# Mask products over 128 output lanes in place of two of 64, in a fused attention and expert kernel

### Which function is being tuned?

```python
q = apply_rope((x @ Wq).reshape(B, T, 2 * H, HD), cos, sin)
k = apply_rope((x @ Wk).reshape(B, T, 2 * KVH, HD), cos, sin)
...
def causal_attn(q, k, v, scale):
    mask = jnp.tril(jnp.ones((T, T), dtype=bool))
    s = jnp.einsum('bthd,bshd->bhts', q, k) * scale
    s = jnp.where(mask[None, None], s, jnp.finfo(s.dtype).min)
    p = jax.nn.softmax(s, axis=-1)
    return jnp.einsum('bhts,bshd->bthd', p, v)
...
attn = attn1 - lambda_full * attn2
```

### What was edited?

The identity behind the mask is stored twice side by side, so that its weights are 32 rows by 128 columns, and one product writes all 128 lanes of the bank. The loop over the two halves of the lanes goes. The table `bits` grows from 6 to 7 blocks of 128 columns. Per unit pair with both kinds of unit there are 8 mask products in place of 16 (four in place of eight for each kind). The streamed table and the columns of the bank that are written stay the same.

```diff
-        bits = sb("bits", [P, 6, P], BF16)
+        bits = sb("bits", [P, 7, P], BF16)
         ident_b = bits[:, 0, :]
-        unit_h = bits[:, 1, :].rearrange("p (h m) -> p h m", h=2)
-        mask_h, turned_h = (bits[:, 2 + 2 * i:4 + 2 * i, :].rearrange("p h (n t) -> p h n t", n=2) for i in range(2))
+        unit_h = bits[:, 1:3, :]
+        mask_h, turned_h = (bits[:, 3 + 2 * i:5 + 2 * i, :].rearrange("p h (n t) -> p h n t", n=2) for i in range(2))
...
             def mask(bk, lo, h, wide, table, first, step, cols, start):
 
-                for c in range(2):
-                    pe.matmul(bk[L * c:L * c + L, :].rearrange("p (n t) -> p n t", t=L)[:, first:first + step * (wide - 1) + 1:step, cols],
-                              unit_h[lo:lo + L // 2, h, :], table[lo:lo + L // 2, h, 0:wide, cols],
-                              start=start, stop=True, skip_group_check=not start)
+                blocks = slice(first, first + step * (wide - 1) + 1, step)
+                pe.matmul(bk[:, :].rearrange("p (n t) -> p n t", t=L)[:, blocks, cols],
+                          unit_h[lo:lo + L // 2, h, :], table[lo:lo + L // 2, h, 0:wide, cols],
+                          start=start, stop=True, skip_group_check=not start)
...
-    unit = (row[:, :, 0] == np.arange(L)).astype(f).reshape(P, 1, P)
+    unit = np.tile((row[:, :, 0] == np.arange(L)).astype(f), (1, 1, 2))
```

### Where does the old version spend its time?

How to read it: one execution, slowest core, us unless ns; L and a number is a source line. 1 busy time by engine, 2 the same in 40 slices (tenths; PEclk the granted TensorE clock), 3 DMA queues, 4 the chain that set the end, 5 groups by cost and what they waited for, 6 DMA issues and landing times.

```text
span 617.1 us, 30829 instructions
## 1 busy us (share of the span) xinstructions
PE 567.1 (92%) x12925; PEld 341.6 (55%) x12925; DVE 502.8 (81%) x1249; ACT 428.1 (69%) x900; POOL 338.2 (55%) x575
## 2 busy tenths in 40 slices
PE   5499999999999999999999999999999898999982
PEld 1245454455554554455455545545555687999972
DVE  4477898998998999899989989999965888766652
ACT  4004788988888898888789888988988444344431
POOL 5322033772677397647738773742755237555674
PEclk9555899999999999999999999999999998999997
DMA  4604313321432341134133313312106664555670
GB/s 114 171 14 109 95 35 92 94 60 35 114 87 58 92 112 49 51 85 119 41 84 96 88 49 86 100 36 61 39 10 215 192 221 146 187 185 193 200 239 21
DMA packets 44083, 62.85 MB, mean 102 GB/s; under 512 B 13436, under 2 KB 35196, under 8 KB 43800
## 3 DMA queue, kind: packets, MB, share of 16 engines
q1 hardware_dynamic: 38888, 54.31, 30.5%
q0 software_dynamic: 2416, 5.08, 2.3%
q10 hardware_dynamic: 2640, 1.48, 0.9%
HBM read 42.79 MB, written 21.65 MB: 104 GB/s over the span
## 4 chain that ended last, share of the span: by engine, by line
PE 48%; DVE 21%; POOL 15%; issue 6%; DMA 5%; ACT 2%; SPq 0%; POOLq 0%; DVEq 0%; ACTq 0%
DVE mr L1378 14%; PE bank L741 10%; PE bank L877 8%; PE bank L674 7%; PE bank L656 6%; PE bank L892 4%; POOL x_all L1216 3%; PE bank L752 3%; PE bank L758 2%; PE bank L794 1%; PE bank L784 1%; PE bank L693 1%; POOL dif L1162 1%; POOL rstd L1213 1%; PE bank L803 1%
## 5 line engine op out<-in xcount | busy, mean ns | idle before, releaser
L1378 DVE TENSOR_REDUCE mr<-bank 128x8 f32<-128x512 f32 x576 | 363.2, 681 | 45.9 <-PE bank L674 43.4
L948 ACT ACTIVATE work<-bank 128x512 f32<-128x512 f32 x576 | 313.5, 599 | 56.1 <-PE bank L693 49.9
L741 PE MATMUL bank<-work,v_aug 128*32 128x256 f32 (+6 forms) x2560 | 172.5, 369 | 0.0
L674 PE MATMUL bank<-kd,qd 24*64 24x192 bf16 (+7 forms) x2048 | 171.7, 296 | 0.0
L693 PE MATMUL bank<-qd,kd 27*64 27x320 bf16 (+7 forms) x2048 | 160.9, 286 | 0.0
L656 PEld LDWEIGHTS bank<-bits 32*64 32x64 bf16 x4608 | 79.4, 105 | 143.2 <-DVE mr L1378 65.7
L656 PE MATMUL bank<-bits 32*64 32x64 bf16 (+2 forms) x4608 | 134.8, 213 | 21.9 <-DMA kd<-qk_parts 11.0
L741 PEld LDWEIGHTS bank<-work,v_aug 128*32 128x32 f32 x2560 | 63.0, 109 | 57.0 <-issue 22.3
L877 PE MATMUL bank<-xr,wbuf 128*128 128x256 f32 (+1 forms) x368 | 73.9, 354 | 4.8 <-DVE xr L1664 4.6
L1128 POOL CAST msplit<-mt 128x32 bf16<-128x32 f32 x32 | 6.8, 212 | 120.8 <-DVE mt L1388 120.8
L674 PEld LDWEIGHTS bank<-kd,qd 24*64 24x64 bf16 x2048 | 69.3, 111 | 0.2 <-issue 0.2
(11 more groups left out here) (198 smaller groups left out, 639.6 us busy)
## 6 DMA issues: line engine op xcount, KB each, us to landing
wbuf<-in_w SPq DMA_DIRECT2D x23, 768.0 KB, 4.4
qk_parts<-parts SPq DMA_DIRECT2D x91, 128.0 KB, 2.7
kd<-qk_parts SPq DMA_DIRECT2D x64, 96.0 KB
qd<-qk_parts SPq DMA_DIRECT2D x62, 96.0 KB
x_sorted<-in_c_pad SPq DMA_DIRECT2D x9, 390.0 KB, 4.3
xr<-x_sorted SPq DMA_DIRECT2D x16, 130.0 KB, 3.6
xt_s<-in_xT SPq DMA_DIRECT2D x8, 256.0 KB, 4.0
xn<-in_x SPq DMA_DIRECT2D x7, 256.0 KB, 4.6
```

What stands on the lines that cost most here:

```text
L674: m = pe.matmul(bk[L * c:L * c + L, cols], qd[lo:lo + KROWS, s % 2, second, c, L * n:L * n + L], kd[lo:lo + KROWS, s % 2, second, c, 0:key ...
L741: m = pe.matmul(pv_b[32 * t:32 * t + 32, lo:hi], v_aug[:, vb, kv + v, kb, :], prob[:, pos, r, lo - back:hi - back], start=piece == 0, stop ...
L948: nc.scalar.activation(prob[:, pos, r, :], st_b[no % ST_RING][:, :], ACT.Exp, scale=HD ** -0.5).then_inc(s_sfree, 1)
L1378: V.tensor_reduce(mr[:, s % 2, u % 2, i, i:i + NB], nat_b[no % NAT_RING][:, :].rearrange("p (n t) -> p n t", t=L), AX.X, ALU.max)\
```

### How fast was the old version?

| what | before |
|---|---|
| time, median of 3 runs | 617.75 us (616.3 to 620.5) |
| profiled execution: its own time, its span | 618.99 us, 617.1 us |
| TensorE matmul busy | 567.1 us (92%), 12925 products |
| TensorE weight load busy | 341.6 us (55%) |
| VectorE busy | 502.8 us (81%) |
| ScalarE busy | 428.1 us (69%) |
| GpSimd busy | 338.2 us (55%) |
| row maxima, L1378, VectorE | 576 of 681 ns |
| exponentials, L948, ScalarE | 576 of 599 ns |
| mask products, L656, TensorE | 4608 of 213 ns mean |

### Faster or slower?

The kernel now needs 31.4% more time.

With the change the kernel takes 819.27 us (median of 10 runs, 806.76 to 854.25) against 617.9 us before (10 runs): ratio 1.314, 95% interval 1.3061 to 1.3219, slower. The profiled execution of the change took 860.33 us, at a mean granted clock of 0.777, and is one of its longer ones; executions of 806.76 and 817.28 us had 0.847 and 0.832. Before, the clock was 0.95. A ratio with its interval compares only the executions within 1.5% of a kernel's fastest, so it need not be the quotient of the two medians.

A forecast was written before the change was run, and what follows sets the result against it. The prediction took TensorE to pace the paired attention stretch: 617.75 us, plus 150 for 288 pairs each 0.5 to 0.55 us longer, minus 20 hidden in waits for VectorE, gives 748 us, range 690 to 805.

The forecast's parts named there:

- The mechanism: In paired attention, each change of array shape empties TensorE's array, about 0.20 us; each unit becomes masks, emptying, scores, emptying.
- One of the gaps it was read from: In the trace before the change, 0.19 us from 128*96 to 128*32, read as emptying where only the columns differ.
- The block of a pair: Masks to scores about 0.2 us, scores to next shape about 0.3 us; for two units 1.0 to 1.05 us.
- What it replaces: A unit pair's masks and scores before the change, running almost in parallel: 0.49 us for both units.
- 20 us in waits for VectorE: Of the 144 to 158 us added over 288 pairs, some 20 us may hide in waits for VectorE.
- The saving: Half of the 4608 mask products go, at 0.01 us a start: perhaps 0.08 us a pair.
- the sum itself: Whole kernel: 617.75 us, plus 150 for the longer pairs, minus 20 hidden in waits for VectorE, gives 748 us.
- The strongest way to the other side: 32-row products count as one shape, nothing empties; 0.05 us saved in each of 288 pairs, about 603 us; faster given 0.13.

### Why was the prediction right in direction and wrong in size?

The main cause is the emptying of TensorE's array at every change of its shape, of which there are three more in each pair of units (a pair is two nat and two st units; nine pairs make one of the 32 super-steps). Of the 201 us lost, an estimated 105 to 116 are those gaps at full clock, and the other 85 to 96 came with the granted clock, 0.832 in a median execution in place of 0.95. Two runs show the cause. The same doubled products, issued for both units ahead of both units' scores, took 650.82 us in place of 819.27. The old masks with one 8-column product of 32\*128 ahead of each unit took 861.43 us.

- **The mechanism** was forecast: masks, emptying, scores, emptying for each unit, read from weight loads that idle 0.20 us with nothing to wait for. It held, also between 32\*64 and 32\*128: in the change the load of the second unit's masks idles 0.20 us. One of the gaps it was read from was misread: the 0.19 us from the 128\*96 load to the next is from start to start, and 0.12 us of it is the load itself, so about 0.07 us are idle. The Trainium skill, "TensorEngine Tiling (Array Packing)", section Key Properties, says that a change of the tiling mode drains TensorE, and that taking another tile does not; the trace agrees, with 0.20 us of idle at the first and about 0.01 us between starts at the second.
- **The block of a pair**, forecast at 1.0 to 1.05 us, took 1.07 us in an undisturbed pair and 1.05 us in the mean of 36 pairs (278.59 to 346.91 us, from the first mask to the next kind of work).
- **What it replaces** was set at 0.49 us for every pair. That is an undisturbed pair. In the mean of 36 pairs before (254.25 to 309.51 us) it was 0.66 us, since the second unit's masks often started later. In five of these pairs their weight load idled 0.25 to 0.45 us until VectorE had freed a bank, as here:

```profile
304.42 0.15 PEld L656 LDWEIGHTS bank<-bits 32*64 32x64 bf16 x8 [0.45 <-DVE mr L1378]
```

So a pair grew by 0.39 us and not by 0.5 to 0.55, and a super-step by 3.27 us. The forecast hid 20 us in waits for VectorE; from a gross 0.58 us times 288 pairs, 167 us, to the estimate of 105 us, 62 us are gone, three times as much. The waits for VectorE and ScalarE that the trace names between the two units of these 36 pairs come to 2.3 us, of the 6 us by which the pairs exceeded 0.49 us; where the rest comes from is not shown.
- **The saving** of half the products was put at up to 0.08 us a pair. With half the mask products left out and no new shape, the kernel took 618.53 us against 619.47, within the measurement: nothing was to be had.
- **The step that failed** is the sum itself: "617.75 + 150 - 20 = 748 us" has no term for the clock. It took from the rows that full clock is granted in this stretch (1.00 over 200 us of the kernel before), and kept it for a TensorE with three more gaps in each pair. With the clock of before the change would take 723 to 734 us by the two estimates, inside the forecast range and 14 to 25 us under the 748 us. The other 85 to 96 us are stretches at half clock, 27.85 us in place of 16.61 for one kind of super-step. That the clock also falls when something else slows TensorE was shown by a kernel with the products of before in which VectorE took 7 of 18 row maxima twice: its clock fell from 0.95 to 0.865 and its time was 735.89 us.
- **The strongest way to the other side**, that all products of 32 rows count as one shape and the time falls to 603 us, did not happen, and even without emptying there was no such gain.

What remains open: why in one execution of the change more super-steps fall at half clock than in another (mean clock 0.847 to 0.768, time 806.76 to 870.79 us), and why it stays at half clock for three and six fortieths of the span in a row, when the kernel with the slower VectorE had no fortieth below 0.7 behind the start. How much of the lower clock comes from the gaps as such, and how much from the changes of shape in themselves, is not shown.

### What carries over to other kernels?

Small products that run side by side are kept side by side by their shape: before one is widened, look at the shape of its neighbours, and if shapes must mix, issue all products of one shape together. The saved instructions bought nothing here (618.53 against 619.47 us with half of the mask products left out), and each extra change of shape cost 0.19 us in an undisturbed pair (0.58 us for three) and 0.13 us in the mean of 36 pairs (0.39 us for three), on the engine that paced the rest. A forecast that slows TensorE down in a stretch at full clock needs a term for the clock: compare stretches at both levels in the trace, and let the range reach to the slower one.

### What did the runs show of the hardware that was not expected?

The granted clock fell to half (1.2 of 2.4 GHz) in the midst of attention, though TensorE never stood without products by the record: the super-step of the change in which it fell (434.97 to 455.98 us) was 21.01 us long and 21.01 us busy. The engine did nothing else before: the super-steps at full clock ahead of the fall had the same lengths as those before them (19.74, 15.84, 16.61 and 16.13 us, batch after batch). In the profiled executions of the kernel before, of the one with a pair's masks all ahead of its scores and of the one with half the masks the mean clock was 0.945 to 0.95. With the change, with the 8-column products of 32\*128, with the nat masks alone doubled and with the slower VectorE it was 0.705 to 0.865. The Trainium skill, "TensorE: Matmul & The Clock Gate", section What's actually happening, says that the throttled state is the default and that activity releases it. The runs agree as far as each begins its attention at half clock and rises to full clock while products run (0.5 in fortieths 2 to 4, then 0.8 and 0.9 in the kernel before); what these runs add is that the clock can fall again with products in flight throughout, and that it also falls in a kernel whose only difference is a slower VectorE (clock 0.865; TensorE busy for 15.06 of 16.47 us in one of its super-steps). Two profiled executions of the change took 860.33 and 870.79 us, with super-steps that agree to 0.01 us at full clock; over all 14 executions each us at half clock went with 0.40 us more time, from 806.76 to 870.79 us.

A change in the columns alone, from 32\*64 to 32\*128, has to wait for products on all rows of the array: the masks of the second unit, on rows that no running product used, still waited 0.20 us in the change, where before they started beside the running ones.
